# An attention and expert block on one core: first stage written out, score products and second products issued two units at a time

### What does this kernel compute?

```python
xn = layernorm(x)
Q, K, V = heads(xn @ wq), heads(xn @ wk), heads(xn @ wv)            # 16 heads of 16
local = softmax(mask(Q K^T / 4)) V                                  # window of 64, blocks of 64 rows
GQ = heads(xn @ wgq)                                                # 8 heads of 16
GK, GV = heads(pool(xn @ wgk)), heads(pool(xn @ wgv))               # pool: mean of 64 rows, 64 latents
rem = (softmax(causal(GQ GK^T / 4)) GV) @ r_out_w
out = sigmoid(Q . gate_local) * local + sigmoid(Q . gate_remote) * rem
gates = softmax(xn @ Wr.T), expert 0 and the best of the other seven, renormalized
ffn = sum_e gates[:, e] * ((silu(xn @ W1[e].T) * (xn @ W3[e].T)) @ W2[e].T)
return x + out @ w_out + ffn
```

### What was edited?

The loops of the first stage over groups are written out. The logits read the normalized copy that is kept, the second ScalarE copy is gone, and the pooling sum is three halving additions on GpSimd with a last reduction on VectorE. The projection pieces of the first group are issued between the groups' logits, through banks 6 and 7; the latent products come after all of them. In the second stage the units of a tile go in the order 0, 1, remote, 2, 3; the scores of units 0 and 1 are issued together, as are those of 2 and 3, into two column halves of banks 0 to 3, and so are their second products. The copies of transposed probabilities get four buffers where there were two, and the steps that end a tile come one step later.

```diff
+            half1 = sa("half1", [P, KD, 2 * SUP, 32])
+            half2 = sa("half2", [P, KD, 2 * SUP, 16])
+            eighth = sa("eighth", [P, KD, NL, 8])
-            pt1 = [xts0[:, j, :] for j in range(2)]
+            pt1 = [xts0[:, j, :] for j in range(2)] + [sa(f"pt{j}", [P, SW])[:] for j in (2, 3)]
-            LAST = (NT - 1) * UN + 10
+            LAST = (NT - 1) * UN + 11
+            FIRST, SECOND = (0, 3), (1, 4)
-                return k // UN, (0, -1, 1, 2, 3)[k % UN]
+                return k // UN, (0, 1, -1, 2, 3)[k % UN]
 # GpSimd, first stage
-                    g.wait_ge(m["xt_act"], NS)
+                    for s_ in range(NS):
+                        g.wait_ge(m["xt_act"], s_ + 1)
+                        part = xnt[:, :, W + SW * s_:W + SW * s_ + SW].rearrange("p k (n c) -> p k n c", n=2 * SUP)
+                        for c_, to in ((32, half1[:]), (16, half2[:]), (8, eighth[:, :, 2 * SUP * s_:2 * SUP * s_ + 2 * SUP, :])):
+                            ins = G.tensor_tensor(to, part[:, :, :, 0:c_], part[:, :, :, c_:2 * c_], ALU.add)
+                            part = to
+                            if c_ > 8:
+                                ch.link(ins)
+                        ins.then_inc(m["xt_pool"], 1)
 # TensorE, first stage
-                    supers(pe, turned)
-                    logits(None, NS - 1)
...
+                    def turned(s):
+                        pe.wait_ge(m["x_norm_t"], s + 1)
...
+                        if s == 4:
+                            first_piece(0)
...
+                        if s > 4:
+                            first_piece(2 * s - 9)
+                            first_piece(2 * s - 8)
+                    for s in range(NS):
+                        turned(s)
+                    logits(NS - 1)
+                    first_piece(7)
+                    first_piece(8)
+                    pe.wait_ge(m["pooled"], 1)
+                    for k in range(KD):
+                        T.matmul(bank[5][:, 0:NL], wraw[:, k, 3 * D + P:3 * D + 2 * P], pool_t[:, k, 0, :], start=(k == 0), stop=(k == KD - 1))
...
+                    last_.then_inc(m["gk_ps"], 1)
+                    pe.wait_ge(m["lg_sb"], NS)
                     pe.wait_ge(m["gk_done"], 1)
 # TensorE, second stage
-                            if k:
+                            if k and k % UN not in SECOND:
                                 pe.wait_ge(m["s_rd"], 2 * k)
...
-                                for w_ in range(2):
-                                    c0 = P * i + W * w_
-                                    for j in range(4):
-                                        last_ = T.matmul(bank[j][W * w_:W * w_ + W, 0:P], qt[32 * j:32 * j + 32, b, o, g2, c0:c0 + W],
-                                                         kt[32 * j:32 * j + 32, b, g2, c0:c0 + P], start=True, stop=True)
-                                last_.then_inc(m["s_ps"], 1)
+                                for o in range(2):
+                                    for w_ in range(2):
+                                        c0 = P * i + W * w_
+                                        for j in range(4):
+                                            last_ = T.matmul(bank[j][W * w_:W * w_ + W, P * o:P * o + P], qt[32 * j:32 * j + 32, b, o, g2, c0:c0 + W],
+                                                             kt[32 * j:32 * j + 32, b, g2, c0:c0 + P], start=True, stop=True)
+                                last_.then_inc(m["s_ps"], 2)
...
-                        if 0 <= n < NT * UN:
+                        if 0 <= n < NT * UN and n % UN not in FIRST:
...
+                                for o in range(2):
+                                    for w_, v_ in enumerate((vs, v3)):
+                                        for j in range(4):
+                                            last_ = T.matmul(bank[6][32 * j:32 * j + 32, P * g2 + W * w_:P * g2 + W * w_ + W],
+                                                             v_[:, i, 4 * g2 + j, o:o + 2, :].rearrange("p c d -> p (c d)"),
+                                                             pt1[(n - 1 + o) % 4][:, P * j + W * w_:P * j + W * w_ + W],
+                                                             start=(o == 0 and w_ == 0), stop=(o == 1 and w_ == 1))
+                            last_.then_inc(m["pv"], 1 if u < 0 else 2)
 # VectorE: the pooling of each group is gone; after the last group
+                    v.wait_ge(m["xt_pool"], NS)
+                    ch.link(V.tensor_reduce(pool_t[:, :, 0, :], eighth[:], AX.X, ALU.add))
 # ScalarE
-                        A.copy(xts[s % 2][:, 0, :], bank[4 * (s % 2)][:])
-                        A.copy(xts[s % 2][:, 1, :], bank[4 * (s % 2) + 1][:])
-                            await_(a, m["pv"], it, 2 * NU, n - 1)
+                            if n > 3:
+                                a.wait_ge(m["pv"], n - 3)
```

More of the change, by code:

```diff
@@ L101, in moe_block @@
         xin = [sb(f"xin{j}", [P, D]) for j in range(2)]
-        names = """consts early w_in bn rcp_d x_norm_t xt_ps xt_dve xt_act lg_ps lg_sb rstd_a rstd_d wprep pool_zero
+        names = """consts early w_in bn rcp_d x_norm_t xt_ps xt_pool xt_act lg_ps lg_sb rstd_a rstd_d wprep pool_zero
             pooled zero_out rt_exp rt_oh rt_pre rt_done gk_ps gk_done gmats wqt_ps wqt_sb wg_ps wg_sb x_hi x_lo half
@@ L165, in moe_block @@
             seen = lambda t: NH if 2 * t + 2 <= NH else NL
-            xts = [xts0[:], qt[:, 1, 0]]
+            cols = lambda k, c, n: xnt[:, k, W + c:W + c + n]
             gqt = sa("gqt", [P, 2, SW])
@@ L169, in moe_block @@
             vs = sa("vs", [P, 2 * SUP, H // 2, 3, HD])
-            wqt = xts0[:, 0, :].rearrange("p (g d) -> p g d", g=2)
+            wqt0 = sa("wqt", [P, 2 * D])
+            half1 = sa("half1", [P, KD, 2 * SUP, 32])
+            half2 = sa("half2", [P, KD, 2 * SUP, 16])
+            eighth = sa("eighth", [P, KD, NL, 8])
+            wqt = wqt0[:].rearrange("p (g d) -> p g d", g=2)
             mx = [sa(f"mx{j}", [P, 4]) for j in range(2)]
@@ L283, in _ @@
                         sp.dma_start(acc[:, SUP * s:SUP * s + SUP, :], xr[:, SUP * s:SUP * s + SUP, :]).then_inc(x_in[s % 2], 16)
-                        if s == 0:
+                        if s == 1:
                             sp.dma_start(wrt[:], wr_t.rearrange("(k p) e -> p k e", p=P)).then_inc(m["w_in"], 16)
@@ L501, in _, with logits @@
                     pe.wait_ge(m["early"], 1)
[L503 to L507, removed]
+                    def logits(s):
+                        pe.wait_ge(m["xt_act"], s + 1)
+                        if s > 1:
+                            pe.wait_ge(m["lg_sb"], s - 1)
                         for t in range(SUP):
                             for k in range(KD):
-                                last_ = T.matmul(bank[2 + s % 2][:, E * t:E * t + E], xts[s % 2][:, k, P * t:P * t + P], wrt[:, k, :],
+                                last_ = T.matmul(bank[2 + s % 2][:, E * t:E * t + E], cols(k, SW * s + P * t, P), wrt[:, k, :],
                                                  start=(k == 0), stop=(k == KD - 1))
                         last_.then_inc(m["lg_ps"], 1)
[L514 to L527, removed]
-                    supers(pe, turned)
-                    logits(None, NS - 1)
                     def three(dst, stat_h, stat_l, mov_h, mov_l, ks):
@@ L547, in project, with first_piece @@
                                      lambda k: wh[:, k, VC:VC + D + 2 * H], lambda k: wl[:, k, VC:VC + D + 2 * H], ks)
[L550 to L556, removed]
+                    def first_piece(p):
+                        if p == 0:
+                            pe.wait_ge(m["wprep"], 1)
+                            pe.wait_ge(m["x_lo"], 2)
+                        if p == 1:
+                            pe.wait_ge(m["wg_sb"], 1)
+                        if p >= 2:
+                            if p - 2 in PA:
+                                pe.wait_ge(m["proj_a"], pa_before(p - 2) + 1)
+                            else:
+                                pe.wait_ge(m["proj_d"], pd_before(p - 2) + 1)
+                        project(p, bank[7 - p % 2]).then_inc(m["proj_ps"], 1)
+                    def turned(s):
+                        pe.wait_ge(m["x_norm_t"], s + 1)
+                        if s > 1:
+                            pe.wait_ge(m["xt_act"], s - 1)
+                        for k in range(KD):
+                            for t in range(SUP):
+                                last_ = T.transpose(bank[4 * (s % 2) + k][:, P * t:P * t + P], xn_t[s % 2][:, t, P * k:P * k + P], ident[:])
+                        last_.then_inc(m["xt_ps"], 1)
+                        if s == 0:
+                            pe.wait_ge(m["w_in"], 16 * 11)
+                        else:
+                            logits(s - 1)
+                        if s == 3:
                             for g2 in range(2):
@@ L577, in _ @@
```

(116 more changed lines are left out.)

15 lines of the change are left out of this document (1 added, 14 removed).

### What did one profiled run look like?

One profiled execution on the slowest core, in us unless ns is written; L12 is line 12 of the kernel. 1 busy time (PEld: TensorE's weight loads), 2 busy tenths in 40 slices (PEclk: granted clock), 3 DMA queues, 4 the chain that ended last, 5 costly groups with the idle time before them and its releaser, 6 DMA issues. The chain is left out here.

```text
span 1129.5 us, 27904 instructions
## 1 busy us (share of the span) xinstructions
PE 1054.8 (93%) x9640; PEld 865.6 (77%) x9641; DVE 595.5 (53%) x2182; ACT 547.8 (48%) x1751; POOL 439.9 (39%) x385
## 2 busy tenths in 40 slices
PE   4987998999999899789999999999998999999998
PEld 4965666666666665468888888888886888888887
DVE  6658777666676767723333333333332444544444
ACT  3445988889898889622222222222222223333222
POOL 8022888445454446835246161724601111011110
PEclk9988999999999999889999999999998999999999
DMA  8453333101010003133040404223001110111110
GB/s 261 149 192 126 112 116 114 23 10 30 2 31 9 23 17 100 39 141 140 28 140 28 141 27 142 99 68 139 28 15 47 57 54 27 35 54 56 56 37 19
DMA packets 53612, 82.76 MB, mean 73 GB/s; under 512 B 6032, under 2 KB 43024, under 8 KB 53264
## 3 DMA queue, kind: packets, MB, share of 16 engines
q1 hardware_dynamic: 39696, 43.80, 12.6%
q0 software_dynamic: 9600, 33.56, 8.6%
q10 hardware_dynamic: 4224, 4.19, 1.1%
HBM read 48.51 MB, written 26.74 MB: 67 GB/s over the span
## 5 line engine op out<-in xcount | busy, mean ns | idle before, releaser
L1196 PE MATMUL bank<-weights,fxh 128*128 x608 | 168.3, 399 | 1.3 <-DVE fxl L1248 1.2
L1352 PE MATMUL bank<-exh,weights 128*128 128x512 f32 x512 | 158.9, 392 | 2.9 <-PEq L1084 2.9
L922 DVE CUSTOM_DVE_ANT_0 wraw<-bank,mask 128x128 f32<-128x128 f32 x512 | 118.1, 286 | 49.6 <-PE bank L615 39.7
L1196 PEld LDWEIGHTS bank<-weights,fxh 128*128 128x128 f32 x608 | 112.7, 190 | 23.3 <-issue 1.8
L1334 POOL DMA_INDIRECT gat<-yg_rows,slot x32 | 30.4, 950 | 244.0 <-DVE acc L1414 202.7
L1253 DVE TENSOR_TENSOR hs<-sl,bank 128x512 f32<-128x512 f32 x76 | 52.3, 688 | 137.4 <-ACT sl L1120 137.3
L1120 ACT ACTIVATE sl<-bank 128x512 f32<-128x512 f32 x76 | 45.5, 599 | 147.1 <-PE bank L1196 147.1
L1215 PE MATMUL bank<-weights,hth 128*128 x608 | 113.6, 288 | 2.2 <-DVE htl L1260 2.2
L1014 ACT COPY xts<-bank 128x512 f32<-128x512 f32 (+1 forms) x160 | 89.8, 561 | 52.4 <-PE bank L626 50.8
L1352 PEld LDWEIGHTS bank<-exh,weights 128*128 128x128 f32 x512 | 96.3, 189 | 22.8 <-issue 3.0
L432 POOL TENSOR_TENSOR wraw<-wraw,fs 128x512 f32<-128x512 f32 (+1 forms) x80 | 80.1, 1001 | 85.4 <-DVE fs L944 68.3
(11 more groups left out here) (230 smaller groups left out, 2331.9 us busy)
## 6 DMA issues: line engine op xcount, KB each, us to landing
st<-in_w_t POOLq DMA_DIRECT2D x21, 1024.0 KB, 7.9
vs<-v SPq DMA_DIRECT2D x64, 96.0 KB, 2.3
xg_rows<-zrow SPq DMA_DIRECT2D x1, 4864.0 KB, 17.8
xin<-xg_rows SPq DMA_DIRECT2D x38, 128.0 KB, 2.1
yg_rows<-ysb SPq DMA_DIRECT2D x38, 128.0 KB, 1.7
acc<-in_x SPq DMA_DIRECT2D x8, 512.0 KB, 5.2
xn_rows<-xn_t ACTq DMA_DIRECT2D x8, 512.0 KB, 3.8
xn_cols<-xnt SPq DMA_DIRECT2D x1, 4096.0 KB, 11.9
```

The lines of the kernel that those rows point to most:

```text
L922: ins = V.tensor_tensor_reduce(sub[k % 2][:, c, :], bank[c][:, 0:P], mask[:, 0 if t == 0 else 1, :], -HD ** -0.5, 3.0e38, ALU.add, ALU.min ...
L1196: last_ = T.matmul(bank[2 * q + ab][:], st_[:, k, :], wt[:, bass.ds(par, 1), k, ab, 512 * q:512 * q + 512].rearrange("p o f -> p (o f)"), ...
L1352: last_ = T.matmul(bank[2 * (c % 2) + ab][:], wt[:, B0, k, ab, P * c:P * c + P], xs[:, k, :], start=(n == 0), stop=(n == 3 * KD - 1))
```

### How long did it take before?

| | |
|---|---|
| median of 3 runs | 1126.91 us (1125.61 to 1133.13) |
| the profiled execution | 1131.32 us, span 1129.5 us |
| first stage, up to the first score | 73.8 us |
| second stage | to about 480 us |
| TensorE busy | 1054.8 us, 93% of the span |
| VectorE, ScalarE, GpSimd busy | 595.5, 547.8, 439.9 us |
| granted clock, mean | 0.982 |

### What was predicted before the run?

The prediction took TensorE to set the pace where the change acts; it counted 17 us gained from pairing and a net 2 us from the first stage, and forecast 1108 us, range 1092 to 1125.

### What happened to the run time?

The edit saved 0.91% of the run time.

The kernel with the change takes 1120.12 us (median of 10 runs, 1114.71 to 1122.89) beside 1130.95 us before on the same chip (10 runs, 1124.91 to 1133.55): ratio 0.9909, 95% interval 0.9891 to 0.9928. It is 0.9% faster, 10.8 us by the medians, where 1.7% was forecast. The profiled execution took 1122.89 us, with a span of 1121.2 us.

A forecast was written before the change was run, and what follows sets the result against it.

The forecast's parts named there:

- TensorE sets the pace: Second stage and end of the first: TensorE was taken as the limit, busy 111.85 of 120 us and 19.62 of 20 us.
- half of a 35 us bound, 17 us: Second stage: pairing saves at most 1.08 us a tile, 35 us over 32 tiles; about half, 17 us, was expected.
- The idle of 0.37 and 0.17 us around the small groups: TensorE's idle before second products and before transposes after scores, paid once per pair: 0.54 us saved a pair, 1.08 a tile.
- does not vanish: First stage: the projections' 13 us or so of work stays, only gaps between them go; net gain 2 us.
- The latent products, now last and in the open: End of first stage: latent key products come last, exposing some 2 us of VectorE work behind them.
- The way to the other side: Second stage: scores wait for VectorE to read the previous pair, 0.5 us at each of 64 pairs; time near 1142 us.
- The last tiles, thought to gain less: Second stage: the last eight tiles or so share GpSimd with the split of the first expert's weights, limiting the pairing's gain.

### Why was the prediction wrong?

The change made the kernel 0.9% faster (1120.12 beside 1130.95 us, ratio 0.9909, interval 0.9891 to 0.9928); 1108 us had been forecast. The main cause of the gain is the projection pieces among the router logits of the first stage: they bring TensorE to its higher clock some groups earlier (at 48.9 us in place of some time between 61.6 and 64.2 us), and the first score comes 5.9 us sooner, at 67.92 in place of 73.82 us. With the new first stage alone the kernel had the ratio 0.9955; with the whole change but the pieces put behind the logits again, 0.9978; with the pairs alone, 0.9983, whose interval reaches 1.0004. The two parts alone make 0.6% together, the change 0.9%; the intervals of about 0.2% each leave open whether they help one another.

- **"TensorE sets the pace" in the second stage, and half of a 35 us bound, 17 us, comes from pairing: this is the step that failed.** The relief came: TensorE was busy 200.11 in place of 209.01 us in the 225 us from 205 to 430. But a tile went from 12.30 to 12.21 us only, and the pairs alone brought 2.6 us by the medians. A busy share of 93% was taken for the limit. Between the output products of tiles 2 and 27 TensorE's work fell from 11.37 to 10.79 us a tile, and its idle time rose from 0.93 to 1.42 us.
- **What the runs show in its place.** TensorE and VectorE hand the same score banks to and fro: scores are written, VectorE reads them, then the next are written, and waits in this hand-over took up most of the relief. Pairing halves some turns and leaves the one at the remote unit: VectorE's wait for remote scores rose from 14.6 to 37.5 us in the 340 us from 100 to 440 while that for local scores fell from 37.8 to 19.8, and TensorE's wait for the remote unit to be read rose from 15.3 to 21.4 us. Leaving out VectorE's maximum over the remote scores, 0.51 us of busy time a tile, made a tile 0.34 us shorter; cutting 1.10 us a tile from ScalarE, which is nearly as busy as TensorE, brought 0.11 us, and 0.20 us in tiles 14 to 25, where the granted clock was 1.00 throughout. The hand-over does not explain every tile. Leaving out the maximum brought 0.53 us a tile in tiles 14 to 25, where pairing brought nothing (12.68 us before, 12.70 after), and 0.13 us in tiles 2 to 13, where pairing brought 0.14. Of those earlier tiles every fourth (5, 9 and 13) takes 10.1 us with TensorE busy throughout, and neither cut shortens it; there TensorE does set the pace. Issuing a pair's scores behind four transposes made a tile 0.48 us longer, but nearly all of it in tiles 2 to 13, where the granted clock was lower too (0.97 in place of 1.00), so it decides little. How much of the mean tile is TensorE's own work stays open: no run takes work from it alone.
- **The idle of 0.37 and 0.17 us around the small groups is paid once for a pair: right in kind, too large in size.** Idle with no releaser fell from 26.0 to 16.7 us before second products and from 22.5 to 20.9 us before transposes, in those 340 us: together about 0.4 us a tile, where 1.08 us was the bound. The Trainium skill's page "TensorEngine Tiling (Array Packing)", section Tiling Modes, says that a change of tiling mode drains TensorE; the trace agrees as far as such idle time stands at changes between 128x128 and smaller tiles, 99 times before second products where there are 55 now.
- **The first stage, where the projections' work "does not vanish" among logits that fill TensorE, for a net gain of 2 us: the sign was right and the size was not.** With this part alone the third stage starts 5.8 us sooner, and the medians differ by 6.5 us. TensorE was busy back to back (19.62 of 20 us), but that was read as full speed. It was not: sixteen logits matmuls took 3.42 us before and take 1.85 us behind the pieces. The 0.63 and 0.39 us of equal piece matmuls stood in the trace of before. The Trainium skill's page "TensorE: Matmul & The Clock Gate", Part 1, says that the array's default is the lower clock and that the events of the clock in a trace should not be fully trusted; the trace agrees, since the granted clock's column shows 1.00 in the first stage where a piece matmul takes 0.63 us, the duration that later goes with 0.53.
- **The latent products, now last and in the open, cost some 2 us: right.** TensorE stands idle for 1.85 us before the first score.
- **The way to the other side, scores of a pair waiting until VectorE has read the pair before, 0.5 us at each of 64 pairs: a real mechanism, not that large.** (Its sum comes to 1144 us rather than 1142: 32 us of waits, less 17, plus 2.) TensorE's waits for VectorE ahead of local scores rose from 18.3 to 26.4 us from 100 to 440 us, about 0.15 us a pair. At the start the pairs cost more: alone they are 6.5 us late at the first output product and 4.4 us late at the third, of which 2.3 us came back by tile 27. The clock is lower there (0.60 in place of 0.97 from 106 to 116 us), and the tile's end comes a step later, behind routing work on VectorE; which of the two it is was not isolated.
- **The last tiles, thought to gain less because GpSimd is shared there (the forecast has the last eight or so, it is the last four), gained most:** from tile 27 to the third stage 47.7 us with the pairs alone, 52.5 before, with a granted clock of 0.91 in place of 0.83 from 460 to 480 us. Why the clock holds better there, and how much of the gain is the clock's, is open.

A way past the hand-over, scores in free column halves of the same banks while VectorE reads the other half, was not tried. The Trainium skill's page "PSUM — Partial Sum Buffer", section "PSUM bank collisions raise a hardware error", says that two engines on one bank and quadrant at once raise an error even at other columns; no run here shows it.

### What carries over to other kernels?

A busy share of 93% says that an engine has much to do, not that it ends last: look for buffers that two engines hand to and fro, and test each engine by taking a known time from it and seeing how much of that the period gives back (here a tenth for ScalarE and two thirds for VectorE; for TensorE a seventh, by a change that also altered the order). Do this by stretches and watch the granted clock in each: one cut was worth 0.13 us a tile in the first half of the stage and 0.53 us in the second. Compare the durations of equal matmuls in different stretches before a stretch counts as full: a stage that is busy throughout can still run at half speed, and here the projection pieces put into it sped up what stands beside them. Try the parts of a change alone; here the part that looked small made most of the gain.

### What did the runs show of the hardware?

In the kernel before, TensorE, busy 19.62 of 20 us from 40 to 60 us, mostly with transposes and eight-column logits matmuls, showed the lower clock (1.2 GHz by the durations) through the logits of all groups. The twelve 512-column projection matmuls from 56.7 us on still took 0.63 us or more each, and those from 64.2 us on 0.39 or 0.40 us. In two other kernels it rose to 2.4 GHz within such a run: at 59.8 us where the pieces stood behind the logits, and at 48.9 us where they stood among them.
